# Folding node blocks on four strips of TensorE's columns in the plain aggregations of a graph network kernel

### What does this kernel compute?

```python
# layer 0: out_norm, in_norm from the degrees
h = x * out_norm[:, None]
msgs = h[src]
agg = jax.ops.segment_sum(msgs, dst, num_segments=N_NODES)
out = agg * in_norm[:, None] @ W + b
...
# layer 2
msgs = x[src]
out = jax.ops.segment_sum(msgs, dst, num_segments=num_nodes)
```

### What was edited?

The seven groups are folded on four strips of 32 output rows in PSUM, group g on strip g mod 4, so each strip has a partial sum of one or two groups. The copy by ScalarE takes 128 rows where it took 32. The turning back multiplies by the stacked identities in place of one identity, so that it also adds the four partial rows.

```diff
-                turned = sb(st, f"turned{stage}", [D, wide])
+                turned = sb(st, f"turned{stage}", [P, wide])
...
-                folded = ps(st, f"folded{stage}", [D, 512])
+                folded = ps(st, f"folded{stage}", [P, 512])
...
-                            done = pe.matmul(folded[:, 0:wide], fold[:, :], masked[:, g, :],
-                                             start=(g == 0), stop=(g == GROUPS - 1))
+                            strip = slice(D * (g % STRIPS), D * (g % STRIPS) + D)
+                            done = pe.matmul(folded[strip, 0:wide], fold[:, :], masked[:, g, :],
+                                             start=(g < STRIPS), stop=(g + STRIPS >= GROUPS))
...
-                            done = pe.matmul(rows[:, D * v:D * v + D], turned[:, P * v:P * v + P], ident[0:D, 0:D],
+                            done = pe.matmul(rows[:, D * v:D * v + D], turned[:, P * v:P * v + P], fold[:, :],
                                              start=True, stop=True)
```

### Where does the old version spend its time?

One profiled execution on the slowest core, in us unless ns is written; L12 is line 12 of the kernel. 1 busy time (PEld: TensorE's weight loads), 2 busy tenths in 40 slices (PEclk: granted clock), 3 DMA queues, 4 the chain that ended last, 5 costly groups with the idle time before them and its releaser, 6 DMA issues. The chain is left out here.

```text
span 10022.0 us, 247727 instructions
## 1 busy us (share of the span) xinstructions
PE 8198.8 (82%) x70331; PEld 6041.6 (60%) x70331; DVE 7331.0 (73%) x17605; ACT 2881.4 (29%) x9379; POOL 6670.6 (67%) x7166
## 2 busy tenths in 40 slices
PE   6888886999899976699958885887886787888587
PEld 5888884776333324577735554775554675555477
DVE  7999995776899977677745557865556884555786
ACT  0222220110566640011113333423333342333342
POOL 1777775776666650177737775977776895777596
PEclk9555557999565557799979998989998997999898
DMA  1111112111333330012124441004443002444100
GB/s 10 12 12 11 12 11 56 29 29 23 80 77 77 77 103 0 7 29 29 29 63 105 108 105 40 26 20 101 105 108 82 22 26 55 106 105 108 37 26 21
DMA packets 1014626, 521.46 MB, mean 52 GB/s; under 512 B 729255, under 2 KB 959937, under 8 KB 1013536
## 3 DMA queue, kind: packets, MB, share of 16 engines
q1 hardware_dynamic: 846850, 442.02, 16.6%
q0 software_dynamic: 160544, 78.50, 6.0%
q10 hardware_dynamic: 7166, 0.08, 0.2%
HBM read 452.17 MB, written 66.85 MB: 52 GB/s over the span
## 5 line engine op out<-in xcount | busy, mean ns | idle before, releaser
L1537 POOL DMA_INDIRECT xs<-node_table,idx x2142 | 2095.9, 979 | 999.9 <-issue 663.5
L1166 POOL DMA_INDIRECT xs<-node_table,idx x1224 | 1213.5, 991 | 1024.6 <-ACT idx L1176 618.9
L1894 POOL TENSOR_TENSOR peak<-alpha,xs_again 128x256 f32<-128x256 f32 x2142 | 1520.5, 745 | 222.3 <-ACT alpha L1915 214.4
L1959 PE MATMUL acc<-peak 128*128 128x128 f32 x9792 | 1333.7, 287 | 200.4 <-DVE sums L1981 181.7
L1959 PEld LDWEIGHTS acc<-peak 128*128 128x128 f32 x9792 | 1197.7, 192 | 332.2 <-DVE sums L1981 287.0
L543 POOL DMA_INDIRECT records_by_destination<-recd_in,row_in x800 | 975.4, 1219 | 349.2 <-issue 229.1
L1614 DVE SCALAR_TENSOR_TENSOR far_masked<-far_srcb,block_of,far_found 128x128 f32<-128x128 f16 (+1 forms) x2142 | 604.4, 341 | 772.2 <-PE far_found L1689 722.5
L983 POOL DMA_INDIRECT messages_by_source<-m_msgs,m_rows x816 | 795.5, 975 | 429.2 <-issue 242.3
L1981 DVE TENSOR_TENSOR sums<-sums,acc 128x256 f32 x2448 | 890.2, 413 | 250.8 <-PE acc L1959 246.6
L1298 DVE SCALAR_TENSOR_TENSOR masked<-srcb,block_of,found 128x256 f32<-128x256 f16 (+1 forms) x1428 | 575.3, 473 | 342.5 <-PE found L1214 342.5
L905 ACT ACTIVATE m_prod<-m_yb,m_recs 128x32 f32<-128x32 f32 x3264 | 694.8, 317 | 423.6 <-DVE m_msgs L949 370.6
(11 more groups left out here) (278 smaller groups left out, 14942.6 us busy)
## 6 DMA issues: line engine op xcount, KB each, us to landing
locb<-loc_rows SPq DMA_DIRECT2D x306, 512.0 KB
xs<-node_table,idx POOLq DMA_INDIRECT x3366
m_locb<-loc_rows SPq DMA_DIRECT2D x102, 512.0 KB
xwin<-node_table SPq DMA_DIRECT2D x2448, 16.0 KB
xs_again<-gathered SPq DMA_DIRECT2D x306, 128.0 KB, 2.0
gathered<-xs SPq DMA_DIRECT2D x306, 112.0 KB
srcb<-src_rows SPq DMA_DIRECT2D x408, 64.0 KB, 2.8
far_srcb<-src_rows SPq DMA_DIRECT2D x612, 32.0 KB
```

What stands on the lines that cost most here:

```text
L1166: pool.indirect_dma_start(out=xs[:, h, D * u:D * u + D], out_offset=None, in_=htab, in_offset=bass.IndirectOffsetOnAxis(ap=idx[:, h, u:u + ...
L1537: pool.indirect_dma_start(out=xs[:, h, D * u:D * u + D], out_offset=None, in_=htab, in_offset=bass.IndirectOffsetOnAxis(ap=idx[:, h, u:u + ...
L1894: pool.tensor_tensor(W[:, h, v, :].rearrange("p (k f) -> p k f", f=D), alpha[:, h, at:at + HEADS].unsqueeze(2).to_broadcast([P, HEADS, D]) ...
L1959: last = pe.matmul(acc[:, u % 4, P * k:P * k + P], W[:, h, u, P * k:P * k + P], hot[:, h, u, :], start=True, stop=True)
```

### How long did it take before?

| what | value |
|---|---|
| time, median of 3 runs | 10014.47 us (10013.83 to 10015.27) |
| profiled execution: its time, its span | 10023.81 us, 10022.0 us |
| TensorE busy (all stages) | 8198.8 us, 82% |
| VectorE busy | 7331.0 us, 73% |
| GpSimd busy | 6670.6 us, 67% |
| ScalarE busy | 2881.4 us, 29% |
| first plain aggregation | from about 1650 us to about 2450 us |
| second plain aggregation | its last 730 us: from 4300 to about 5030 us |
| fold matmuls, records, mean | 2856, 379 ns |

### Did it help?

The edit hardly moved the run time (+0.43%).

The changed kernel takes 10060.28 us (median of 5 runs, 10044.31 to 10072.34), the kernel before 10014.47 us (5 runs, 10009.13 to 10020.34): ratio 1.0043, 95% interval 1.0029 to 1.0057. It is slower by some 46 us, about as much as it was forecast to be faster.

What follows compares the result with a forecast made beforehand. GpSimd was to bound each half at 7.75 us instead of TensorE's 7.94: 204 x 0.19 = 39 us, plus 6 us at the stage starts, so 10014.5 - 45 = 9969 us, range 9938 to 10000.

Steps and rivals of the forecast that it cites:

- The fold gets shorter: TensorE's fold in each half: seven products take two rounds on four strips, 0.86 us, 2.1 us less.
- GpSimd takes over as the bound: Both stages: TensorE would need about 5.8 us a half, so GpSimd sets the pace at 7.75 us.
- What a half of GpSimd takes: Six gathers at 1.25 us pitch, 7.5 us; the sixth lasts 1.21 instead of 0.95 us: 7.75 us.
- The gain at each stage's start: Two folds precede the first sweep while GpSimd waits 11.21 us: about 3 us saved each stage, 6 in all.
- The way to the other side: Idling TensorE's clock falls: a half near 10.6 us, time near 10,085 us with a fifth so; unlikely, slower 0.05.
- A lengthening that vanishes: GpSimd's sixth gather in each half no longer lengthened: a half of 7.5 us, time near 9918 us.

### Why was the prediction wrong?

The change lets TensorE fold seven groups on four strips of columns at once, in two plain aggregations of 102 halves each. The forecast was 9969 us (9938 to 10000), against 10014.47 us before; measured were 10060.28 us.

**The fold gets shorter: right.** Fourteen records at 0.216 us, 3.0 us a half, were to shrink to 0.86 us. Their starts now lie within 0.86 us, where they were 2.81 us apart, and TensorE waits about 2 us in each half. The Trainium skill says on the page "TensorEngine Tiling (Array Packing)", section "Key Properties", that tiles operate independently; the trace agrees, with these 0.86 us.

**GpSimd takes over as the bound: right.** After the change all its gathers follow each other at the issue gap of 0.30 us, but for one wait at the start of each stage, and TensorE waits for them before its sweeps (1.19 us in one half). Its waits in the two stages shrank by 41.5 us, where 45 were forecast.

**What a half of GpSimd takes: wrong, and this turned the sign.** The step was "Six gathers at a pitch of 1.25 us are 7.5 us; the sixth lasts 1.21 instead of 0.95 us while VectorE writes its one-hots: 7.75 us." The 0.26 us were taken for a property of the sixth gather. They were the effect of where it starts. A gather that starts between 0.34 us before the one-hots of windows and 0.92 us into them ended 0.82 us after they end, so it costs more the earlier it starts: 0.26 us when it starts 0.82 us into the one-hots, 0.76 us at 0.33, 1.4 us when it starts 0.34 us before them; one that starts earlier still costs nothing. Before the change TensorE's fixed half of 7.94 us held this start at 0.8 us in 200 of 202 cases. With TensorE no longer the bound it lies anywhere from -0.3 to 0.9 us, and the mean lengthening is 0.64 us instead of 0.28. GpSimd's half is 7.5 + 0.64 = 8.14 us where 7.75 were forecast; measured from sweep to sweep were 8.14 and 8.07 us in the two stages, against 7.94 before.

That is the main cause of the loss. The gathers of the two stages took 73.1 us more, where the forecast left them as they were, and with the 41.5 us of waits saved the gathering parts became 31.6 us longer, of the 36.5 us by which the two profiled spans differ. Of the rest, 4.4 us lie behind the second stage, in work that the change does not touch and that took between 4984 and 4998 us in the five profiled kernels. The medians of the runs differ by 45.8 us; the profiled execution of the kernel before was itself 9 us above its median.

It was isolated in three ways. With one operand of the one-hots moved to PSUM, which leaves their duration at 1.21 us, the changed kernel took 9922.51 us, and its gathers 950 ns each instead of 1051. The same edit in the kernel before the change left it at 10014.33 us, since TensorE is the bound there. And with 2.2 us of useless products for TensorE added to each half, the changed kernel took 9991.95 us, 68 us less than without them: with a half of 7.76 us the long gather stayed at its favourable place, 0.8 us into the one-hots. This last run also shows that the forecast half of 7.75 us exists, here while a TensorE that never waits keeps the pace of the one-hots.

The Trainium skill, page "SBUF — State Buffer", section "Who interferes with whom", has the rule that a VectorE instruction with two SBUF inputs contends with a GpSimd instruction that reads SBUF. The runs agree: the one-hots had two inputs in SBUF, the gathers read their indices there, and with one input in PSUM the lengthening was gone.

**The gain at each stage's start: right, and small.** Two folds ahead of the first sweep were to give 3 us a stage. GpSimd's long wait fell from 11.21 to 7.85 us at the start of the first stage and from 12.10 to 7.85 us at the start of the second, 7.6 us in all where 6 were forecast; they are part of the 41.5 us.

**The way to the other side: wrong.** The slower outcome was expected from TensorE's clock. The forecast priced a half at the lower clock at 10.6 us; no run has such a half. The granted clock was 0.98 over 700 us of the first stage, with nine dips, each shorter than a half; over 400 us of the second it was 1.00, and the halves there were slower as well (8.07 against 7.94 us). GpSimd waited for nothing in either stage, and the 8.8 us by which the first stage's gathering part is longer than the second's are the difference of their lengthenings. So the dips can have cost time only by moving the place of the long gather; whether they did was not measured. In the run with the operand in PSUM TensorE still waited in each half, its clock was 1.00, and the gain was larger than forecast.

**A lengthening that vanishes: right as a price.** The forecast said that without it a half is 7.5 us and the time near 9918 us; removed by moving the operand it gave 7.5 us and 9922.51 us.

Not settled is why the long gather's start in the changed kernel prefers 0.3 us and 0.6 to 0.9 us. VectorE's phase follows the landing of the gathers, for which the sweep waits, and so the two engines drag each other; no run varied that.

### What carries over to other kernels?

When the bound moves from one engine to another that stands close behind, the second engine's durations as read before are those of its old phase. Look at every instruction of it that is longer than its siblings, find what it overlaps, and ask what it would take at any other start, since the slack that fixed the phase is what the change removes. A collision that costs nothing under the old bound may be the largest term under the new one, and may be cheaper to remove (here by one operand's place) than to rearrange.

### What did the runs show of the hardware?

- An indirect DMA of GpSimd (0.94 to 0.95 us alone) that starts between 0.34 us before and 0.92 us after the start of a float32 comparison of VectorE with both inputs in SBUF (128x1024, 1.21 us) ended 0.82 us after it, in 202 cases of the kernel before and 202 of the changed kernel. It took up to 2.37 us. One that started earlier and overlapped the comparison with its end alone took 0.94 us (144 cases of the changed kernel).
- The comparison itself was never lengthened, not even where the gather had started first: 1.20 to 1.23 us in all 204 halves of every kernel here.
- The same comparison with one input in PSUM took the same time (1.205 us) and did not lengthen the gathers. Neither did the masking or the additions to the sums, which have an input in PSUM. The short one-hots of lanes (125x256, one input, 0.27 us) lengthened 22 gathers of the changed kernel with the operand in PSUM by 0.06 to 0.12 us each; these started 0.03 to 0.09 us into them.
- Fold records on other strips of columns started before the last sweep record on the first strip (4802.83 against 4802.93 in the run with useless products), so strips overlap across different products too. That was worth 0.2 us a half.
